# Layer norm and router weights folded into one 136-column product, and experts picked and ranked eight tiles at a time

### What does this kernel compute?

```python
def ffn(s):                                   # s = layernorm(x), no scale or bias
    x = s.reshape(B * T, -1)
    h = rmsnorm(x @ W_in.T, in_norm_w)
    logits = h @ Wr.T                         # 8 experts
    _, idx = jax.lax.top_k(logits + expert_bias, 2)
    sel = jnp.take_along_axis(logits, idx, axis=-1)
    g_topk = jax.nn.softmax(sel, axis=-1)
    ...                                       # out = sum over experts of gate * rmsnorm(expert(h), enorm_w[e])
    return (rmsnorm(out, out_norm_w) @ W_out.T).reshape(B, T, -1)

x = x + 0.5 * ffn(layernorm(x))
x = x + attention(layernorm(x))
x = x + 0.5 * ffn(layernorm(x))
```

### What does the change do?

The mean subtraction and the router's weights are folded into a matrix of 136 columns once, at the start (`fold`), so that one product of the transposed x gives both the unscaled h and the unscaled logits; GpSimd's normalisation, the second transpose, ScalarE's second copy and the router's own product are gone. The layer norm's deviation enters through the small terms of `add_eps`. Picking and ranking are moved from the routing stage into VectorE's loop of the router stage, once per two groups (`route`), with the ranks made on TensorE (`rank`). The loops of that stage are written out (`turns`), the barrier between router and routing stage is gone, and some loads are issued in another order. At the end of the expert stage the gates are made for two picks rather than eight experts, which also replaces the five VectorE steps at the head of the mixing stage.

```diff
+def turns(count, steps):
+    for t in range(count + max(lag for lag, _ in steps)):
+        for lag, fn in steps:
+            if 0 <= t - lag < count:
+                fn(t - lag)
...
             for n in range(1, len(X_PIECES) - 1):
                 load_x(n)
-            for dst, name in LATER_LOADS:
-                sp.dma_start(dst[:, :], d[name]).then_inc(loaded, 16)
...
+                if n == 1:
+                    for dst, name in LATER_LOADS:
+                        sp.dma_start(dst[:, :], d[name]).then_inc(loaded, 16)
...
+                def product_in(i):
...
                     for k in range(QUAD):
-                        last = pe.matmul(psum[:, 2 + u, k * P:(k + 1) * P], ln_t[:, u, k * P:(k + 1) * P], w_in[:, :],
+                        a = (k % 2) * WIDE_IN
+                        last = pe.matmul(psum[:, 2 + 2 * u + k // 2, a:a + WIDE_IN], ln_t[:, u, k * P:(k + 1) * P], w_all[:, :],
                                          start=True, stop=True)
                     last.then_inc(h_product, 1)
...
+                def rank(i):
+                    if i % PAIR < PAIR - 1:
+                        return
...
+                    pe.wait_ge(picked_ready, layer * PAIRS + c + 1)
+                    pe.matmul(ranks, before_bf[:, :], picks, start=True, stop=False, skip_group_check=True)
+                    for t in range(CT - 1):
+                        pe.matmul(ranks[:, t + 1:CT, :], ones_bf[:, :], picks[:, t:t + 1, :].broadcast_to([P, CT - 1 - t, EXPERTS]),
+                                  start=False, stop=False, skip_group_check=True)
+                    pe.matmul(ranks, ones_bf[:, :], earlier[:, c % 2, :].unsqueeze(1).broadcast_to([P, CT, EXPERTS]),
+                              start=False, stop=True, skip_group_check=True).then_inc(rank_done, 1)
...
-                staggered(pe, GROUPS, 2, [(3, turn_ln), (6, turn_h), (4, product_in), (7, router)])
+                turns(GROUPS, [(4, rank), (1, product_in), (0, turn_x)])
...
-                staggered(act_e, GROUPS, 2, [(3, keep_ln_t), (6, keep_h_t), (4, square_h), (0, root_variance)])
+                turns(GROUPS, [(2, root), (1, square_h), (0, keep_x_t)])
...
-                staggered(pool, GROUPS, 2, [(1, normalise)])
...
+                def add_eps(i):
+                    u = i % 2
+                    dve.wait_ge(stats_done, off + i + 1)
+                    dve.tensor_scalar(eps_here[:, u, :], mean_var[:, u, :, 1], RMS_EPS, RMS_EPS * LN_EPS, ALU.mult, ALU.add).then_inc(added_eps, 1)
+                    dve.wait_ge(sumsq_done, off + i + 1)
...
+                    dve.scalar_tensor_tensor(out=mean_sq[:, u, :], in0=sumsq[:, u, :], scalar=1.0 / P, in1=eps_here[:, u, :],
+                                             op0=ALU.mult, op1=ALU.add).then_inc(with_eps, 1)
...
+                def find_first(value, out):
+                    then(dve.tensor_reduce(top_value[:, :], value, AX.X, ALU.max))
+                    then(dve.tensor_tensor(marked[:, :, :], value, over_experts(top_value[:, :]), ALU.is_equal))
+                    then(dve.tensor_tensor(marked[:, :, :], marked[:, :, :], over_chunk(priority[:, :]), ALU.mult))
+                    then(dve.tensor_reduce(top_mark[:, :], marked[:, :, :], AX.X, ALU.max))
+                    then(dve.tensor_tensor(out, marked[:, :, :], over_experts(top_mark[:, :]), ALU.is_equal))
+
+                def route(i):
+                    if i % PAIR < PAIR - 1:
+                        return
...
+                    then(dve.tensor_tensor(biased[:, :, :], logits[:, a:b, :], over_chunk(rbias[:, :]), ALU.add))
+                    find_first(biased[:, :, :], pick[:, 0, a:b, :])
+                    then(dve.scalar_tensor_tensor(out=first[:, :, :], in0=pick[:, 0, a:b, :], scalar=-3e38, in1=biased[:, :, :],
+                                                  op0=ALU.mult, op1=ALU.add))
+                    find_first(first[:, :, :], pick[:, 1, a:b, :])
+                    dve.tensor_tensor(picked_bf[:, c % 2, :, :], pick[:, 0, a:b, :], pick[:, 1, a:b, :], ALU.add).then_inc(picked_ready, 1)
+                    dve.wait_ge(picked_ready, layer * PAIRS + c + 1)
+                    then(dve.tensor_reduce(here[:, :], picked_bf[:, c % 2, :, :].rearrange("p t e -> p e t"), AX.X, ALU.add))
+                    added = dve.tensor_tensor(earlier[:, (c + 1) % 2, :], earlier[:, c % 2, :], here[:, :], ALU.add)
...
+                    dve.wait_ge(rank_done, layer * PAIRS + c + 1)
...
+                    then(dve.tensor_tensor(rank_parts[:, :, :, :], pick[:, :, a:b, :],
+                                           ranks.unsqueeze(1).broadcast_to([P, TOP, CT, EXPERTS]), ALU.mult))
+                    then(dve.tensor_reduce(pair_slot[:, :, a:b], rank_parts[:, :, :, :], AX.X, ALU.add))
...
-                staggered(dve, GROUPS, 2, [(5, scale_h), (1, reciprocals), (0, statistics), (8, keep_logits)])
+                turns(GROUPS, [(4, route), (3, scale_h), (1, add_eps), (0, statistics)])
...
-                then(dve.tensor_tensor(scratch[:, :, :], logits[:, :, :], over_tiles(rbias[:, :]), ALU.add))
...
-                for e in range(EXPERTS):
-                    last = dve.tensor_tensor_scan(slot_of[:, :, e], ones[:, 0:TILES], picked[:, :, e],
-                                                  first_slot[:, e:e + 1], ALU.mult, ALU.add)
-                then(last)
...
+                then(dve.tensor_tensor(offsets.rearrange("p w t e -> p (w t) e"), pick[:, :, :, :].rearrange("p w t e -> p (w t) e"),
+                                       first_slot[:, :].unsqueeze(1).broadcast_to([P, TOP * TILES, EXPERTS]), ALU.mult))
+                then(dve.tensor_reduce(pair_place[:, :, :], offsets, AX.X, ALU.add))
+                then(dve.tensor_tensor(pair_slot[:, :, :], pair_slot[:, :, :], pair_place[:, :, :], ALU.add))
```

More of the change, by code:

```diff
@@ L37 @@
 SCATTER_LAG = 7
+PAIR = 2
+PAIRS = GROUPS // PAIR
+CT = PAIR * QUAD
+WIDE_IN = P + EXPERTS
 def wait(engine, semaphore, value):
@@ L123, in build @@
         logits = sb("logits", [P, TILES, EXPERTS])
[L124 to L127, removed]
+        pick = sb("pick", [P, TOP, TILES, EXPERTS])
+        sel = sb("sel", [P, TOP, TILES])
+        w_all, w_turned = sb("w_all", [P, WIDE_IN]), sb("w_turned", [P, P])
+        biased, marked, first = sb("biased", [P, CT, EXPERTS]), sb("marked", [P, CT, EXPERTS]), sb("first", [P, CT, EXPERTS])
+        top_value, top_mark = sb("top_value", [P, CT]), sb("top_mark", [P, CT])
+        picked_bf = sb("picked_bf", [P, 2, CT, EXPERTS], BF16)
+        here, earlier = sb("here", [P, EXPERTS]), sb("earlier", [P, 2, EXPERTS], BF16)
+        rank_parts = sb("rank_parts", [P, TOP, CT, EXPERTS])
+        ones_bf, before_bf = sb("ones_bf", [P, P], BF16), sb("before_bf", [P, P], BF16)
+        priority = sb("priority", [P, EXPERTS])
         wide = sb("wide", [P, BACK * TOP * QUAD * ROW])
-        beats = wide[:, 0:TILES * EXPERTS * EXPERTS // 2].bitcast(BF16).rearrange("p (t a b) -> p t a b", a=EXPERTS, b=EXPERTS)
         over = wide[:, 0:EXPERTS * TILES].rearrange("p (e t) -> p e t", e=EXPERTS)
+        offsets = wide[:, 0:TOP * TILES * EXPERTS].rearrange("p (w t e) -> p w t e", w=TOP, e=EXPERTS)
         ended = wide[:, 0:EXPERTS * SLOT_TILES].rearrange("p (t e) -> p t e", e=EXPERTS)
@@ L258, in _ @@
                 load_x(n)
[L259 to L262 removed]
+                if n == 1:
+                    for dst, name in LATER_LOADS:
+                        sp.dma_start(dst[:, :], d[name]).then_inc(loaded, 16)
+                    for dst, name in ROW_LOADS:
+                        sp.dma_start(dst, d[name].partition_broadcast(P)).then_inc(loaded, 16)
             def ffn(layer, stage):
@@ L296, in ffn @@
                     staggered(sp, GROUPS, BACK, [(0, load_back), (10, store_x)])
-                end_stage(sp, stage + 3)
+                end_stage(sp, stage + 2)
             ffn(0, 2)
-            end_stage(sp, 6)
-            ffn(1, 7)
+            end_stage(sp, 5)
+            ffn(1, 6)
             sp.wait_ge(x_stored, 16 * GROUPS)
@@ L310, in ffn, with turn_x @@
                 off = layer * GROUPS
-                def turn_ln(i, u):
-                    pe.wait_ge(normed, off + i + 1)
-                    wait(pe, ln_t_ready, off + i - 1)
-                    for k in range(QUAD):
[L317 to L321, removed]
+                def turn_x(i):
+                    u = i % 2
+                    if layer == 0 and i in X_PIECES:
+                        pe.wait_ge(x_loaded[X_PIECES.index(i)], 16)
+                    wait(pe, x_t_ready, off + i - 1)
+                    for k in range(QUAD):
+                        last = pe.transpose(psum[:, u, k * P:(k + 1) * P], x[:, i * QUAD + k, :], ident[:, :])
+                    last.then_inc(x_turned, 1)
@@ L322, in product_in @@
+                def product_in(i):
+                    u = i % 2
+                    if layer == 0 and i == 0:
+                        pe.wait_ge(folded, 6)
```

(149 more changed lines are left out.)

99 lines of the change are left out of this document (27 added, 72 removed).

### What did one profiled run look like?

One profiled execution on the slowest core, in us unless ns is written; L12 is line 12 of the kernel. 1 busy time (PEld: TensorE's weight loads), 2 busy tenths in 40 slices (PEclk: granted clock), 3 DMA queues, 4 the chain that ended last, 5 costly groups with the idle time before them and its releaser, 6 DMA issues. The chain is left out here.

```text
span 1658.8 us, 38220 instructions
## 1 busy us (share of the span) xinstructions
PE 1345.1 (81%) x9628; PEld 1179.1 (71%) x9629; DVE 1070.3 (65%) x2886; ACT 852.6 (51%) x2715; POOL 1001.0 (60%) x1037
## 2 busy tenths in 40 slices
PE   5645999999999936888888667746899999999937
PEld 5634899999999925455555346634899999999925
DVE  4699444444444478699999997689344444444478
ACT  4634555555555555544444324624455555555545
POOL 4334677777767521798887665324677777776622
PEclk8879899999999956899999997869899999999966
DMA  6500111111111152000000001200111111111155
GB/s 174 210 12 0 43 44 45 45 44 44 45 43 45 37 153 61 1 2 0 0 0 0 1 1 31 72 1 0 39 45 45 43 45 45 43 45 43 39 155 161
DMA packets 83281, 78.83 MB, mean 48 GB/s; under 512 B 11424, under 2 KB 72480, under 8 KB 82848
## 3 DMA queue, kind: packets, MB, share of 16 engines
q1 hardware_dynamic: 65824, 42.04, 9.0%
q0 software_dynamic: 17408, 36.24, 7.6%
HBM read 47.28 MB, written 30.97 MB: 47 GB/s over the span
## 5 line engine op out<-in xcount | busy, mean ns | idle before, releaser
L977 DVE TENSOR_TENSOR act_t<-silu,psum 128x512 f32<-128x512 f32 x272 | 187.1, 688 | 306.5 <-ACT silu L578 303.9
L728 POOL DMA_INDIRECT out_dram<-slot_out,scatter_now x272 | 270.0, 993 | 169.7 <-DVE slot_out L982 85.6
L721 POOL DMA_INDIRECT slot_h<-h_dram,gather_now x272 | 272.1, 1000 | 87.0 <-issue 69.9
L394 PE MATMUL psum<-slot_ht,ln 128*128 128x128 f32 x2176 | 299.7, 281 | 11.5 <-issue 5.2
L397 PE MATMUL psum<-slot_ht,ln_t 128*128 128x128 f32 x2176 | 289.0, 276 | 0.0
L406 PE MATMUL psum<-w_down,act_t 128*128 x2176 | 287.6, 275 | 1.2 <-DVE act_t L977 1.2
L394 PEld LDWEIGHTS psum<-slot_ht,ln 128*128 128x128 f32 x2176 | 266.2, 193 | 30.2 <-issue 24.3
L397 PEld LDWEIGHTS psum<-slot_ht,ln_t 128*128 128x128 f32 x2176 | 266.5, 193 | 0.0
L406 PEld LDWEIGHTS psum<-w_down,act_t 128*128 128x128 f32 x2176 | 264.8, 192 | 1.6 <-issue 1.6
L578 ACT ACTIVATE silu<-psum 128x512 f32<-128x512 f32 x272 | 161.9, 595 | 171.0 <-PE psum L397 170.8
L972 DVE COPY ln<-w_gate 128x512 f32 x272 | 115.7, 426 | 129.2 <-PE psum L397 125.3
(11 more groups left out here) (174 smaller groups left out, 2304.4 us busy)
## 6 DMA issues: line engine op xcount, KB each, us to landing
wide<-out_dram SPq DMA_DIRECT2D x64, 264.0 KB, 3.3
h_dram<-h SPq DMA_DIRECT2D x32, 256.0 KB, 2.3
slot_h<-h_dram,gather_now POOLq DMA_INDIRECT x272, 2.6
out_dram<-slot_out,scatter_now POOLq DMA_INDIRECT x272, 2.3
out_x<-x SPq DMA_DIRECT2D x16, 256.0 KB, 3.3
w_gate<-in_wg SPq DMA_DIRECT2D x1, 2048.0 KB, 7.8
w_up<-in_wu SPq DMA_DIRECT2D x1, 2048.0 KB, 12.3
w_down<-in_wd SPq DMA_DIRECT2D x1, 2048.0 KB, 16.6
```

The lines of the kernel that those rows point to most:

```text
L394: pe.matmul(psum[:, 1 + u % 2, c * P:(c + 1) * P], gate_now[:, u % 2, c * P:(c + 1) * P], slot_ht[:, u % 2, :], start=True, stop=True)
L721: pool.indirect_dma_start(out=slot_h[:, u % 4, :], out_offset=None, in_=h_dram[:, :], in_offset=bass.IndirectOffsetOnAxis(ap=gather_now[:, ...
L728: pool.indirect_dma_start(out=out_dram[:, :], out_offset=bass.IndirectOffsetOnAxis(ap=scatter_now[:, u:u + 1], axis=0), in_=slot_out[:, u ...
L977: dve.tensor_tensor(act_t[:, u % 2, :], silu[:, u % 2, :], psum[:, 3 + u % 2, :], ALU.mult).then_inc(act_done, 1)
```

### How fast was the old version?

| | |
|---|---|
| time, median of 3 runs | 1657.93 us (1652.04 to 1662.76) |
| the profiled execution's own time, and its span | 1660.67 us, 1658.8 us |
| busy, share of the span: TensorE (PE), VectorE (DVE), ScalarE (ACT), GpSimd (POOL) | 81%, 65%, 51%, 60% |
| first layer: router stage, on VectorE | 4.97 to 69.4 us |
| first layer: routing up to the first one-hot | 69.95 to 97.92 us |
| second layer: routing up to the first one-hot | 1067.27 to 1095.24 us |

### What did the forecast say?

VectorE was taken to set the pace in both stretches touched. Per layer, +47 us calls, -16 us routing and -9 us pipeline and barrier give +22; with some 5 us less in the first layer, +39 us: 1697 us, range 1672 to 1724.

### Did it help?

Change in run time: +6.5%.

The changed kernel takes 1760.7 us (1757.89 to 1765.09) against 1659.2 us, a ratio of 1.065 (95% interval 1.059 to 1.071): 101.5 us slower. The forecast was 1697 us, so the direction held and the size did not.

A forecast was written before the change was run, and what follows sets the result against it.

The forecast's parts named there:

- A group's pace stays at about 2.65 us: Router stage loop: VectorE keeps statistics, h and logits, so one group still takes about 2.65 us from h to h.
- a wait of `add_eps` for the squares: Router loop, turns with a `route` call: the product stands behind the ranks; with the ranks' wait some 1.5 us per call.
- A call costs 4.3 us of short steps and 1.5 us of waits, 47 us per layer: Router loop: each `route` call is seventeen 0.26 us steps plus waits, nearly 6 us; eight calls add 47 us per layer.
- Routing behind the loop shrinks from 28 to 12 us: After the router loop: 5.8 us before the first one-hot and about 6 us of counts and offsets remain, gaining 16 us.
- Shorter pipeline and missing barrier give 9 us per layer: Router stage and its end: lag 4 instead of 8 and no barrier give perhaps 9 us back per layer.
- In the first layer one call falls into a wait for the stores of h, some 5 us less: First layer's router loop: one `route` call falls into a wait for stores of h, costing some 5 us less.
- The strongest way to the other side, hidden waits and short calls, 1655 us: Router loop: 0.17 us steps and hidden waits make a call 3 us, -1 us per layer, about 1655 us.

### Why the direction was right and the size wrong

The main cause of the 101.5 us is a wait in every group of the router stage. VectorE scales h of group i-2, only then may TensorE overwrite that half of the product's place in PSUM (TensorE's result memory) with the product of group i, and VectorE itself needs the squares of that product a moment later. So product, squares and hand-overs, mostly 3.43 us, run while VectorE stands still; in the trace these waits are 101.9 us over 32 groups. With h scaled one turn earlier, and nothing else changed, they fell to 38.5 us and the kernel from 1760.7 to 1701.93 us.

The second cause is the calls that pick and rank experts in the loop: eight of 4.53 us per layer, 36.2 us, replace 16.8 us of routing behind it, so both layers lose 39 us. With h earlier and all tiles picked in one call behind the loop the kernel took 1665.12 us, within 1.4% of the kernel before.

The direction was no luck: the prediction had the calls cost more than the routing gives back, and with h scaled one turn earlier, and so most of the wait taken out, the kernel was still some 43 us slower than before. That this 1701.93 us lies so near the forecast of 1697 is partly chance: the calls cost less than forecast, and 38.5 us of waits are left that the sum did not have. Step by step:

- *A group's pace stays at about 2.65 us.* This is the step that failed. It compared VectorE's work before and after, which is nearly equal, and didn't ask what each engine waits for in the new order of turns. The pace without a call became 5.82 us. From the first to the last h of the second layer it was 39.3 us before (1023.90 to 1063.18) and is 111.2 us after (1068.23 to 1179.42), or 79.5 us without its seven calls: 40 us where the sum had nothing. The prediction did see a wait of `add_eps` for the squares, but only in the eight turns per layer with a call, behind the ranks. It stands in all sixteen, and the ranks have no part in it: turns with and without a call both show 3.43 us.
- *A call costs 4.3 us of short steps and 1.5 us of waits, 47 us per layer.* The steps were nearly right: a call takes 4.53 us, with 0.26 us from one step to the next (seventeen of these are 4.4). The waits were too large and in the wrong place: the ranks arrive at most 0.11 us after VectorE is ready for them, since two short steps hide the rest. Eight calls are 36 us.
- *Routing behind the loop shrinks from 28 to 12 us.* Nearly right: 11.2 us.
- *Shorter pipeline and missing barrier give 9 us per layer.* About half of it shows. From the first statistics to the first h, and from the last h to the work behind it, the second layer took 11.1 and 4.1 us before, 9.7 and 0.7 us after: 4.8 us less. With the three terms above that is 40 + 36 - 17 - 5, or 54 us of the 55 by which the second layer's router and routing stages grew (82.4 to 137.4 us); the forecast had 22.
- *In the first layer one call falls into a wait for the stores of h, some 5 us less.* It fits: before, VectorE waited 8.27 us for these stores in the first layer's loop, and after it does not; the two stages grew by 48.1 us there, 6.9 us less than in the second layer. No run shows this by itself.
- *The rest of the program.* The sum had nothing for it. The folding delays the first statistics by 2.7 us, and everything outside the two stages takes 8.5 us less; no run takes these 8.5 us apart.
- *The lower clock.* The prediction left it out. In the first layer's loop the granted clock was 0.88 before, with TensorE busy 49.1 us of 59, and is 0.57 after; there TensorE, with less to do and waiting between, was busy 30.9 us of 96. The product of 136 columns mostly took 2.15 us; with TensorE filled by idle products it took 1.17 us in the groups where the clock rose. That is up to 1.0 us of each wait of 3.43 us; the wait is there at either level.
- *The strongest way to the other side, hidden waits and short calls, 1655 us.* A short step took 0.26 us and not 0.17. Taking most of the wait out and the calls out of the loop led to 1665.12 us; no version's median came out below the kernel before. In none of these versions did the work taken off GpSimd, TensorE and ScalarE turn into a gain in time.

The Trainium skill, on the page "VectorE: DVE Perf Modes", section "The TRN2 errata — SBUF-src ops pay a fixed extra latency per instruction", says that many small tiles pay a fixed cost each where one large tile pays it once, and advises 512 elements or more. The traces agree: the reduction that finds the largest value took 0.22 us on 64 elements in the loop and 0.69 us on 512 in the one call behind it, so eight chunks of 64 cost 1.76 us where one pass costs 0.69.

### What carries over to other kernels?

When a loop over engines is reordered, write down for each buffer who must release it and in which turn of that engine the release stands. Here VectorE released a buffer in the same turn in which it needed what is then written there, and the loop ran in series although the buffer had two halves; one number, the lag of h behind the statistics, 2 turns instead of 3, was worth 58.8 us. Work cut into chunks to run inside a loop pays its fixed cost once per chunk, so look whether it falls into idle time of its engine. Here it did not: with half as many calls, each on twice the tiles, the waits stayed at 102.4 us and the time fell by 18.0 us.

### What was not expected?

- With less work for TensorE, its product became slower. In the second layer's router stage the mean granted clock was 0.87 before (1011 to 1067 us) and 0.58 after (1065 to 1180 us), and products nobody reads brought a part of it back (0.77 in the same stretch). Four products of 128 columns took 1.06 us before, as the line below shows, and four of 136 columns mostly 2.15 us after.
- With nine bf16 products for the ranks VectorE was held up by 0.11 us behind two short steps, where two fp32 products before, with no step between, had cost it 1.17 us; 65 of the bf16 products in one call cost 8.29 us.

```profile
42.65 1.06 PE L324 MATMUL psum<-w_in,ln_t 128*128 128x128 f32 x8
```
